# A graph layer on one core: counting by an accumulating compare, the second bias moved to TensorE, and a re-ordered start

## The diff under test

Five edits:
- `count_below`: for each tile one `tensor_scalar` with `accum_out` compares and adds up, in place of one compare and one reduction over both tiles.
- The bias `b2`: GpSimd's `add_bias` on `x_sb` goes; TensorE multiplies a row of ones by a row of `b2` into the output's PSUM ahead of the second layer.
- The table `comb_rows` is stored from SyncE's queue behind the loads of `x`, not from ScalarE's.
- ScalarE subtracts the means of the first two slices into `h_sb` and then squares each slice whole; VectorE alone normalizes all four slices, and ScalarE's `scale` goes.
- At the start the order on VectorE is changed, and ScalarE makes its half of `h_parts` ahead of the first `copy_counts`; VectorE's half comes after batch 1, not 2.

```diff
-                    act.wait_ge(mean_made, s + 1)
-                    for t in range(CUTS[s], CUTS[s + 1]):
-                        last = nc.scalar.activation(sq_sb[:, t, :], x_sb[:, t, :], ACT.Square, bias=mean[:, t:t + 1])
-                    last.then_inc(squared, 1)
...
+                    if s < ACT_SLICES:
+                        act.wait_ge(mean_made, s + 1)
+                        for t in range(CUTS[s], CUTS[s + 1]):
+                            last = nc.scalar.activation(h_sb[:, t, :], x_sb[:, t, :], ACT.Identity, bias=mean[:, t:t + 1])
+                        last.then_inc(centered, 1)
+                        act.wait_ge(centered, s + 1)
+                    else:
+                        act.wait_ge(mean_sub, s - ACT_SLICES + 1)
                     nc.scalar.activation(sq_sb[:, at, :], h_sb[:, at, :], ACT.Square).then_inc(squared, 1)
...
+                sp.wait_ge(comb_made, 2)
+                for rows in row_groups:
+                    sp.dma_start(comb_dram[0:E, :].rearrange("(p e) w -> p (e w)", p=ROWP)[rows, :],
+                                 comb_sb[rows, :].bitcast(i32)).then_inc(comb_out, 16)
...
                 root()
                 take_codes(0)
-                scale()
+                take_part()
...
-                        if j == 0 and u == 2:
-                            take_part()
...
                     if j >= 2:
-                        pool.wait_ge(below_made, j - 1)
+                        pool.wait_ge(cnt_made, j - 1)
...
-                    if j >= 2:
-                        add_bias(j - 2)
-                add_bias(DTS - 2)
-                add_bias(DTS - 1)
...
-                    nc.vector.tensor_tensor(below[j % 2][:, 0:n, :], g2[j % 2][:, 0:n, :],
-                                            bc(nodes, [P, n, STEP]), ALU.is_lt).then_inc(below_made, 1)
-
-                def count_below(j):
-                    n = tiles_in(j)
-                    find_below(j)
-                    dve.wait_ge(below_made, j + 1)
-                    nc.vector.tensor_reduce(cnt[j % 2][:, 0:n], below[j % 2][:, 0:n, :], AX.X, ALU.add).then_inc(cnt_made, 1)
+                    for h in range(n):
+                        col = 2 * j + h
+                        last = nc.vector.tensor_scalar(below[j % 2][:, h, :], g2[j % 2][:, h, :], node_f[:, col:col + 1], 0.0,
+                                                       ALU.is_lt, ALU.add, accum_out=cnt[j % 2][:, h:h + 1])
+                    last.then_inc(cnt_made, 1)
...
-                    dve.wait_ge(bias_added, f + 1)
...
+                sum_features(0)
                 take_rows()
-                for s in range(ACT_SLICES):
-                    find_mean(s).then_inc(mean_made, 1)
-                for s in range(ACT_SLICES, SLICES - 1):
+                negative_mean(0).then_inc(mean_made, 1)
+                sum_features(1)
+                negative_mean(1).then_inc(mean_made, 1)
+                for s in range(ACT_SLICES, SLICES):
                     subtract_mean(s)
+                variance(0)
                 count_below(0)
                 set_pointers(0)
-                subtract_mean(SLICES - 1)
-                for s in range(SLICES):
+                for s in range(1, SLICES):
                     variance(s)
                 count_below(1)
                 set_pointers(1)
+                reciprocal_root()
+                normalize(0, ACT_SLICES)
                 match(0)
-                normalize()
+                normalize(ACT_SLICES, SLICES)
...
-                        if j == 0 and b == 2:
+                        if j == 0 and b == 1:
                             rest_of_h()
...
+                    n = P if f < LAST else NLAST
+                    nc.tensor.matmul(out_ps(f)[0:n, 0:tiles_in(f) * F], ones[0:1, 0:n], b2_row[:, 0:tiles_in(f) * F],
+                                     start=True, stop=False, skip_group_check=True)
                     for h in range(tiles_in(f)):
-                        n = P if f < LAST else NLAST
                         last = nc.tensor.matmul(out_ps(f)[0:n, h * F:(h + 1) * F], hid_sb[:, h * P:h * P + n], w2_sb[:, :],
-                                                start=True, stop=True)
+                                                start=False, stop=(h == tiles_in(f) - 1), skip_group_check=True)
```

More of the change, by code:

```diff
@@ L169, in build_gnn_layer @@
         mean = sb("mean", [P, NT])
-        shift = sb("shift", [P, NT])
         var = sb("var", [P, NT])
@@ L177, in build_gnn_layer @@
         b1_col = sb("b1_col", [HID, 1])
-        b2_all = sb("b2_all", [P, F])
+        b2_row = sb("b2_row", [1, 2 * F])
         agg_sb = sb("agg_sb", [P, 2 * P])
@@ L229, in build_gnn_layer @@
         first_made, rows_found, rows_made_idx = sem("first_made"), sem("rows_found"), sem("rows_made_idx")
[L230 to L233, removed]
+        mean_made, centered, mean_sub, squared, var_made, std_made = (
+            sem("mean_made"), sem("centered"), sem("mean_sub"), sem("squared"), sem("var_made"), sem("std_made"))
+        h_made, h_out, part_made = sem("h_made"), sem("h_out"), sem("part_made")
         rest_in_parts = sem("rest_in_parts")
-        bias_added = sem("bias_added")
         rows_in = [sem("rows_in0"), sem("rows_in1")]
-        below_made, cnt_made, rp_made = sem("below_made"), sem("cnt_made"), sem("rp_made")
+        cnt_made, rp_made = sem("cnt_made"), sem("rp_made")
         shifted, shift_made = sem("shifted"), sem("shift_made")
@@ L315, in load_weights @@
                     sp.dma_start(b1_col[:, :], b1[:].rearrange("(p o) -> p o", o=1)).then_inc(w_in, 16)
-                    sp.dma_start(b2_all[:, :], b2[:].rearrange("(o f) -> o f", o=1).to_broadcast([P, F])).then_inc(w_in, 16)
+                    sp.dma_start(b2_row[:, 0:F], b2[:].rearrange("(o f) -> o f", o=1)).then_inc(w_in, 16)
+                    sp.dma_start(b2_row[:, F:2 * F], b2[:].rearrange("(o f) -> o f", o=1)).then_inc(w_in, 16)
                 for j in range(DTS):
@@ L340, in _ @@
                                      dst[E - 1:E].rearrange("(p e) -> p e", e=1)).then_inc(next_in, 16)
-                        sp.wait_ge(h_made, SLICES - ACT_SLICES)
-                        sp.wait_ge(h_scaled, ACT_SLICES)
+                        sp.wait_ge(h_made, SLICES)
                         sp.dma_start(h_dram.rearrange("(t p) f -> p t f", p=P), h_sb[:, :, :]).then_inc(h_out, 16)
@@ L355, in _ @@
                 nc.scalar.copy(comb_nodes, dst_sb[:, 0:PER]).then_inc(comb_made, 1)
[L356 to L359, removed]
-                for s in range(ACT_SLICES):
-                    act.wait_ge(mean_made, s + 1)
-                    for t in range(CUTS[s], CUTS[s + 1]):
-                        last = nc.scalar.activation(sq_sb[:, t, :], x_sb[:, t, :], ACT.Square, bias=mean[:, t:t + 1])
-                    last.then_inc(squared, 1)
-                for s in range(ACT_SLICES, SLICES):
-                    at = slice(CUTS[s], CUTS[s + 1])
-                    act.wait_ge(mean_sub, s - ACT_SLICES + 1)
+                for s in range(SLICES):
+                    at = slice(CUTS[s], CUTS[s + 1])
+                    if s < ACT_SLICES:
[6 more added lines that the diff above has]
+                        act.wait_ge(mean_sub, s - ACT_SLICES + 1)
                     nc.scalar.activation(sq_sb[:, at, :], h_sb[:, at, :], ACT.Square).then_inc(squared, 1)
@@ L373, in root @@
                                          scale=1.0 / F).then_inc(std_made, 1)
[L375 to L381, removed]
                 def take_part():
-                    act.wait_ge(h_made, SLICES - ACT_SLICES)
-                    act.wait_ge(h_scaled, ACT_SLICES)
+                    act.wait_ge(h_made, SLICES)
                     nc.scalar.activation(h_parts[:, :, 0, :], h_sb[:, :, :], ACT.Copy, scale=H_SCALE).then_inc(part_made, 1)
@@ L413, in relu @@
                     act.wait_ge(hid_made, f + 1)
-                    act.wait_ge(w_in, 80)
+                    act.wait_ge(w_in, 96)
                     if f >= 1:
@@ L544, in make_rel @@
                                             ALU.subtract, ALU.subtract).then_inc(rel_made, 1)
[L546 to L553, removed]
                 edge_tables()
@@ L588, in per_node, with sum_features @@
                     return bc(ap[:, CUTS[s]:CUTS[s + 1]].rearrange("p (t o) -> p t o", o=1), [P, count, F])
-                def find_mean(s):
+                def sum_features(s):
                     at = slice(CUTS[s], CUTS[s + 1])
@@ L593, in find_mean, with negative_mean @@
                     chain(nc.vector.tensor_reduce(mean[:, at], x_sb[:, at, :], AX.X, ALU.add))
+                def negative_mean(s):
+                    at = slice(CUTS[s], CUTS[s + 1])
                     return nc.vector.tensor_scalar(mean[:, at], mean[:, at], -1.0 / F, None, ALU.mult)
@@ L597, in subtract_mean @@
                     at = slice(CUTS[s], CUTS[s + 1])
-                    chain(find_mean(s))
```

(30 more changed lines are left out.)

## What the kernel has to compute

```python
h = jnp.maximum(_layernorm(x, axis=-1), 0.0)
# the layer:
msg = h[src] + edge_attr
agg = segment_sum(msg, dst, num_segments=6250)
out = x + relu(agg @ W1 + b1) @ W2 + b2      # W1 64x128, W2 128x64
```

## Where the time went without the edit

| what | value |
|---|---|
| time, median of 3 runs | 471.05 us (470.24 to 472.27) |
| the profiled execution: its own time, its span | 470.84 us, 469.0 us |
| PE, PEld busy | 396.1 us, 348.9 us |
| DVE busy | 430.0 us (92%) |
| ACT busy | 379.1 us (81%) |
| POOL busy | 374.1 us (80%) |
| chain that ended last | POOL 43%, PE 18%, DVE 14%, issue 13%, ACT 7%, DMA 4% |
| on that chain: POOL x_sb L551 | 4% |
| L551 POOL x_sb, 25 times | 33.9 us busy, 1359 ns each |
| L379 ACT h_sb from 30.39 us on, 24 times | 8.06 us |

### One profiled run, no edit

The page is one execution under the profiler, slowest core; times in us unless marked ns, Lnnn a source line. Parts: engine busy times, 40 slices in busy tenths (PEclk is TensorE's granted clock), DMA queues, the critical chain, the costliest instruction groups (busy, mean ns, idle before and its releaser), DMA issues.

```text
span 469.0 us, 25882 instructions
## 1 busy us (share of the span) xinstructions
PE 396.1 (84%) x11316; PEld 348.9 (74%) x11316; DVE 430.0 (92%) x600; ACT 379.1 (81%) x524; POOL 374.1 (80%) x226
## 2 busy tenths in 40 slices
PE   0113599899999999999899999999999999998993
PEld 0102488688889788888888887888888798897883
DVE  4697999999999999999999899999999999989851
ACT  2569878888988898898789789889888888987920
POOL 5384899889999899999989899989999987816700
PEclk9999999999999999999999999999999899999998
DMA  9859217875755864675485476467558457645300
GB/s 198 232 133 273 67 31 218 204 205 173 193 145 141 220 156 129 182 195 154 125 217 144 118 211 165 126 178 190 134 145 221 131 146 194 173 134 144 112 8 11
DMA packets 142758, 73.55 MB, mean 157 GB/s; under 512 B 26780, under 2 KB 140686, under 8 KB 142518
## 3 DMA queue, kind: packets, MB, share of 16 engines
q1 hardware_dynamic: 139241, 65.32, 51.8%
q0 software_dynamic: 3168, 4.90, 4.2%
q10 hardware_dynamic: 234, 1.65, 0.9%
HBM read 66.98 MB, written 4.86 MB: 153 GB/s over the span
## 4 chain that ended last, share of the span: by engine, by line
POOL 43%; PE 18%; DVE 14%; issue 13%; ACT 7%; DMA 4%; POOLq 0%; SPq 0%; DVEq 0%
POOL ell L531 19%; POOL g L511 11%; PE sum_ps L875 7%; DVE lo_hot L700 5%; PE sum_ps L889 4%; POOL x_sb L551 4%; POOL r_f L518 4%; PE count_ps L861 4%; ACT counts L427 4%; DVE hi_hot L700 3%; POOL rel_rows L542 3%; ACT h_sb L379 2%; DVE e_hot L717 2%; DMA ell<-comb_rows,ell_idx 2%; DMA g<-in_dst,row_i 1%
## 5 line engine op out<-in xcount | busy, mean ns | idle before, releaser
L427 ACT ACTIVATE counts<-count_ps 128x882 f16<-128x882 f32 (+2 forms) x369 | 324.7, 987 | 37.6 <-PE count_ps L861 37.0
L700 DVE TENSOR_TENSOR lo_hot<-lo_table,codes 128x3328 bf16<-128x3328 bf16 (+3 forms) x123 | 227.4, 1849 | 0.6 <-PE count_ps L861 0.4
L531 POOL DMA_INDIRECT ell<-comb_rows,ell_idx x50 | 139.7, 2795 | 36.9 <-issue 14.0
L875 PE MATMUL sum_ps<-counts,h_parts 128*128 128x256 f16 (+1 forms) x1225 | 145.8, 273 | 0.0
L861 PE MATMUL count_ps<-hi_hot,lo_hot 64*128 64x49 bf16 x6256 | 114.8, 184 | 28.6 <-ACT counts L427 14.7
L861 PEld LDWEIGHTS count_ps<-hi_hot,lo_hot 64*128 64x128 bf16 x6256 | 97.6, 94 | 44.9 <-issue 21.5
L875 PEld LDWEIGHTS sum_ps<-counts,h_parts 128*128 128x128 f16 x1225 | 114.7, 99 | 18.4
L889 PE MATMUL sum_ps<-e_hot,edges 128*64 128x24 f32 x3528 | 113.1, 217 | 2.4 <-issue 2.4
L889 PEld LDWEIGHTS sum_ps<-e_hot,edges 128*64 128x64 f32 x3528 | 107.4, 138 | 5.5 <-issue 2.9
L700 DVE TENSOR_TENSOR hi_hot<-hi_table,codes 128x1300 bf16<-128x1300 bf16 (+3 forms) x123 | 104.1, 846 | 0.0
L511 POOL DMA_INDIRECT g<-in_dst,row_i x49 | 83.2, 1698 | 17.7 <-issue 11.5
(11 more groups left out here) (107 smaller groups left out, 198.1 us busy)
## 6 DMA issues: line engine op xcount, KB each, us to landing
edges<-in_edge_attr SPq DMA_DIRECT2D x294, 192.0 KB
h_rows<-h_sb SPq DMA_DIRECT2D x1, 1568.0 KB, 11.0
x_sb<-in_x SPq DMA_DIRECT2D x4, 384.0 KB, 10.4
out<-o_sb SPq DMA_DIRECT2D x24, 64.0 KB, 1.7
comb_rows<-counts ACTq DMA_DIRECT2D x1, 1443.8 KB
dst_rows<-in_dst SPq DMA_DIRECT2D x49, 18.0 KB
ell<-comb_rows,ell_idx POOLq DMA_INDIRECT x50, 5.2
g<-in_dst,row_i POOLq DMA_INDIRECT x49
```

The costliest lines, as they stand in the source:

```text
L427: nc.scalar.activation(counts[j % 2][:, :, 0:2 * half].rearrange("p s (h i) -> p h s i", h=2)[:, :, :, first + a:first + b], count_ps[u % ...
L531: nc.gpsimd.indirect_dma_start(out=ell[j % 2][0:rows, h, :, :].rearrange("p s w -> p (s w)"), out_offset=None, in_=comb_dram[:, :], in_off ...
L700: return nc.vector.tensor_tensor(out_ap.rearrange("p i (a t) -> p i a t", t=2), bc(table_ap.rearrange("p (o a t) -> p o a t", o=1, t=2), [ ...
L875: last = nc.tensor.matmul(sum_ps[m % 2][:, 0:cols], parts[:, s, :], counts[m % 2][:, s, 0:cols], start=(s == 0), stop=False, skip_group_ch ...
```

## A guess before measuring

The prediction took VectorE to bound the rounds. It summed 5 us from VectorE, 2 us back to TensorE, 2 us gained at the start and 0.5 us for the table store to 4.5 us less: 466.5 us, between 462 and 470.5 us.

## On the chip

Faster: a run takes 1.6% less time than it did.

The changed kernel takes 465.64 us (median of 10 runs, 462.53 to 470.1). The kernel before, run again beside it, now has 473.01 us over 10 runs (470.24 to 477.63). The ratio is 0.9842 with an interval of 0.9797 to 0.9888, so 1.6% or about 7 us less. The profiled execution of after took 466.48 us, its span is 464.8 us, against 470.84 and 469.0 us before: this pair of traces holds 4.2 us of difference.

What follows compares the result with a forecast made beforehand.

Steps and rivals of the forecast that it cites:

- The short count: In each round's compare and reduction on VectorE: 0.61 us falls to about 0.47 us, so 0.14 us less.
- VectorE bounds the rounds: In the rounds: VectorE, busy 49.83 of 50 us, sets the pace; 0.24 us less a round, about 5 us over some 20.
- The bias product: TensorE's extra f32 product each round: 0.3 us, half in its slack; returns perhaps 1 us, plus 1 us in last rounds.
- The lighter GpSimd: In each round, VectorE's hi_hot beside GpSimd's bias: without that bias some of 0.27 us back, say 0.1 us on average.
- The start: Before the rounds: VectorE's 3.47 us wait goes, 2 us gained; storing the table behind x costs 0.5 us.
- The sum: Over the whole kernel: 5 - 2 + 2 - 0.5 = 4.5 us less, about 466.5 us.
- The other side: Rounds: accumulating compare costs 0.2 us more, TensorE sets pace; 0.3 us a round lost, about 475 us (slower: chance 0.08).

## Review

### Why the prediction was right in its sum and wrong in its steps

The main cause of the measured outcome is the new start. In the traces VectorE begins the tables of round 1 at 43.51 us and not at 47.63 us, 4.1 us earlier. With the new start alone the kernel took 469.88 us against 474.16 us (ratio 0.990). With the bias on TensorE, as in the changed kernel, adding the new start moved the ratio from 0.998 (interval 0.9940 to 1.0026) to 0.989 (0.9837 to 0.9939), 4.5 of the 7 us. The short count brought it from there to 0.984, but these intervals overlap (0.9837 to 0.9939 and 0.9797 to 0.9888), and the clear rounds of the two kernels (those in which TensorE's granted clock stayed full) are equally long, 16.48 and 16.47 us, so the last 2 us are not explained. The move of the bias is worth nothing in any of three pairs: alone 0.998, on top of the new start 0.989 against 0.990, on top of start and short count 0.984 both ways.

This order of causes holds for a kernel with TensorE's bias. With the bias left on GpSimd the short count alone gave more than the start (467.67 us, 0.9825), and adding the start to it gave nothing (0.9837).

Point by point:

- **The time** was given as 466.5 us in 462 to 470.5; it is 465.64 us. The gain was given as 4.5 us from 471.05 us. Over more runs before is 473.01 us, and the gain about 7 us.
- **"VectorE bounds the rounds"**, with TensorE's new product half hidden behind it, was the step that failed. It was read from one stretch of 50 us in which VectorE was busy 49.83 us and TensorE 48.00. For the kernel before it holds in part: the short count alone, 0.13 us less work on VectorE, took 0.28 us off a clear round, but in the next two stretches VectorE was busy only 48.86 and 47.62 us, and in the two longest rounds (17.41 and 17.54 us) it waited 1.04 and 1.61 us for a gather of GpSimd. For the changed kernel it does not hold. There VectorE is busy 48.9 to 49.2 us in 50 from 147 us on, and the chain goes through TensorE for 67% of the span. With the bias product left out, and nothing in its place, the kernel took 456.7 us and its rounds 16.04 us in place of 16.45: the engine with 48.5 busy us set the pace, and the one with 49 followed it. The trace of before already had rounds of 16.02 to 16.05 us, the length to which rounds fall without the product, and between the third and the 22nd none shorter.
- **The bias product** was put at 0.3 us a round, half of it hidden in TensorE's idle time, and 2 us over the kernel. It takes 0.41 us (239.59 to 240.00 us), and none of it is hidden: 25 times 0.41 is 10 us, and leaving it out gave 8.9 us. This term was mis-sized by a factor of four or more. The error was to take the 2 us in 50 in which TensorE stood idle as free for a new product. Between 97 and 345 us TensorE is idle for 7.4 us with the product and 7.2 us without it; 6.9 us of the first are waits for ScalarE to free a count buffer, and the product did not fill them.
- **The short count** was put at 0.14 us less on VectorE; it is 0.13 us (0.53 to 0.40). The price was right. The Trainium skill says of it, in the page "VectorE: DVE Perf Modes", section "Two Vector instructions with no wait between them", that an operation with an accumulator output is two instructions, the main one and a read of the accumulator. The trace agrees: 0.27 us and then 0.08 us, with the next operation starting together with that read. What it is worth depends on who has the pace. Alone it took 6.5 us off (0.9825), and clear rounds fell from 16.47 to 16.19 us; under the new product it changes no round (16.48 with the old count, 16.47 with the new).
- **The lighter GpSimd** was to give VectorE about 0.1 us a round, 2 us in all, through a shorter table beside the bias. That did not come: the 128x1300 table took 870 ns on average before and 880 ns after (97 to 345 us). Taking the bias away is worth more by another way, and it is hidden here. With the bias on GpSimd and all else as in the changed kernel, the kernel took 465.29 us (0.984); with no bias anywhere, 456.7 us (0.96). So GpSimd's bias costs 2.4% or 8.6 us, TensorE's product 2.4% or 8.9 us, and moving the one to the other gives nothing. The forecast had 2 us on either side: both sizes were wrong, and the errors cancel. Part of the 8.6 us goes with TensorE's clock, 0.984 on average against 0.995; the clear rounds differ by 0.14 us only, some 3 us in all.
- **GpSimd's busy time** is no measure of its work in a single stretch. Over the span it fell by 33.2 us, about the 33.9 us of the bias, but from 147 to 197 us only from 45.95 to 44.60 us. Its conversion of `dst` rows, 2.0 us each on average between 107 and 369 us before, takes 3.5 us each now, and its wait for VectorE's indices grew from 0.7 to 17.6 us between 97 and 345 us. The Trainium skill, in the page "SBUF — State Buffer", section "SBUF: two separate sides", says that VectorE and GpSimd have one pair of ports in common, for which an operation of GpSimd contends with those of VectorE that run in a 2-port mode or, if GpSimd's reads SBUF, have two inputs in SBUF, and that whichever starts first holds the pair for its whole instruction while the other is blocked. The trace agrees in kind: in the kernel before, the bias took 1.42 us beside VectorE's tables (at 209.04 us) and 0.45 us where it began while VectorE stood idle (at 262.19 us), and in the changed kernel an indirect gather takes between 0.945 and 4.978 us on GpSimd. No run shows that it is the ports.
- **The start** was put at 2 us less, with 0.5 us back for storing the table behind `x`. It is 4.1 us. VectorE's wait of 3.47 us for ScalarE's half of `h_parts` went, as forecast. The 1.9 us of normalizing that VectorE took over from ScalarE, and ScalarE's extra squares, were charged but cost nothing at the end: before, VectorE waited 1.44 us for the row numbers and 2.80 us for the first gather of `dst`, and after 0.52 and 1.68 us, so that its first table begins at 31.11 us, not 31.66 us. The first gather of `dst` landed at 22.67 us and not 21.55 us (at 21.66 to 22.67 us in the five traces with the new start, 21.02 to 21.55 us in the three with the old), and the first gather of edge lists began at 24.53 and not 23.54 us; but VectorE began to work on these lists (`hi_m`) at 28.9 us in both, so the later store had no price. The extra work went into waits that VectorE had, and that was not looked for.
- **The sum** came out by luck, since errors cancel: 5 us from VectorE less 2 us to TensorE in the rounds against none measured in clear rounds, and 1.5 us in the start against 4.1.
- **The other side** was a TensorE that sets the pace with its new product, and 475 us. The mechanism came true and the time did not: rounds of before were not 16.04 us but 16.47 us on average, so an even 16.45 us lost nothing. Against the kernel with the short count, the new start and GpSimd's bias, whose clear rounds are 16.22 us, it is a loss in the rounds; that kernel took 465.29 us all the same, with a lower mean clock (0.984 against 0.989).

What stays open: why the new start alone, with the rounds' code unchanged, had clear rounds of 16.19 us and not 16.47. The start moves the engines against each other, and GpSimd's gathers, which need VectorE's indices and for which VectorE waits, may then lie better; no run isolates that. Open too is why start and count do not add up with the bias on GpSimd: 0.990 and 0.9825 alone, 0.9837 together. The old start with the short count and TensorE's bias was not run.

### What to carry to other kernels

Where several engines are over 90% busy, do not take the busiest of one stretch as the bound: look for the shortest rounds in the trace before, ask which engine's work fills them, and price anything added to that engine in full. Here a product of 0.41 us on TensorE cost 0.41 us a round, though TensorE was idle for 2 us in 50, since these were waits that the product did not fill. An edit that pays alone (here the short count) may change no round beside another that raises a second engine's limit. A move of work from one engine to another has two prices, and only a run with the work left out shows them apart. Edits of one change are best timed one by one.

### What the runs showed of the hardware

- The granted clock fell from 1.0 to 0.5 for about 3.5 us, in one trace for 6.9 us, once to three times in each execution traced, also after stretches where TensorE had no gap. A round with such a fall took 1.5 to 3.6 us more than its neighbours: 1.8 us in all in the trace of before, 8 us in the trace of the new start alone (three rounds of 18.39, 19.03 and 19.14 us against 16.19). That is as much as the edits under study bring.
- A product that contracts a single row (1x128 by 1x128, f32) still keeps TensorE for 0.41 us; the two of the second layer behind it, which contract 128 rows into 64 columns each, take 0.59 us together (240.00 us to the edge sums at 240.59 us).
